# Scores of the first block formed a second time as keys by queries, with the exponential taken straight from them

**Trace summary.** How to read it: one execution, slowest core, us unless ns; L and a number is a source line. 1 busy time by engine, 2 the same in 40 slices (tenths; PEclk the granted TensorE clock), 3 DMA queues, 4 the chain that set the end, 5 groups by cost and what they waited for, 6 DMA issues and landing times.

```text
span 625.2 us, 11634 instructions; the slowest of 8 cores (611.3 to 625.2 us)
## 1 busy us (share of the span) xinstructions
PE 556.2 (89%) x4102; PEld 446.5 (71%) x4102; DVE 378.5 (61%) x830; ACT 318.1 (51%) x799; POOL 314.4 (50%) x399
## 2 busy tenths in 40 slices
PE   0899999978889999999999999897897798778997
PEld 0666766965679989877787787565784497447996
DVE  5678875767554455456655545453569568966442
ACT  2498997386342224546535535542368536853211
POOL 6543000911459999767338446022202995114994
PEclk9999999998998889899999999799899689979889
DMA  8192400396035547885776767300057438702440
GB/s 237 39 206 52 136 2 3 110 236 211 1 97 168 168 157 208 231 219 164 197 196 177 191 173 184 119 2 1 17 148 225 153 102 225 214 1 68 160 143 34
DMA packets 37960, 84.00 MB, mean 134 GB/s; under 512 B 4240, under 2 KB 19216, under 8 KB 37904
## 3 DMA queue, kind: packets, MB, share of 16 engines
q1 hardware_dynamic: 37904, 83.28, 47.0%
HBM read 70.15 MB, written 13.11 MB: 133 GB/s over the span
## 4 chain that ended last, share of the span: by engine, by line
PE 71%; DVE 12%; DMA 7%; issue 4%; ACT 4%; SPq 1%; ACTq 0%; DVEq 0%
PE in L419 11%; PE in L420 10%; PE in L421 10%; PE turn L1432 8%; PE mix L1467 7%; PE score L1416 5%; PE score L1404 3%; PE in L1467 3%; DMA q_stack<-scratch_q_l 2%; PE score L419 2%; PE score L421 2%; PE score L420 2%; DMA scratch_q_l<-chunk_parts 2%; PE in L1432 2%; DVE score L1115 1%
## 5 line engine op out<-in xcount | busy, mean ns | idle before, releaser
L812 POOL TENSOR_TENSOR w_low<-w_raw,w_high 128x256 fp32r<-128x256 f32 x336 | 253.0, 786 | 90.0 <-DVE w_high L1017 85.9
L807 POOL TENSOR_SCALAR w_high<-w_raw 128x1024 fp32r<-128x1024 f32 (+1 forms) x50 | 50.0, 1001 | 203.4 <-PE in L421 121.5
L895 ACT ACTIVATE probs<-score,neg_max 128x512 f32<-128x512 f32 x128 | 89.1, 697 | 35.7 <-DVE neg_max L1106 34.7
L1432 PE MATMUL turn<-ident,probs 128*128 128x128 f32 x560 | 89.6, 285 | 12.1 <-ACT probs L895 11.8
L1432 PEld LDWEIGHTS turn<-ident,probs 128*128 128x128 f32 x560 | 70.9, 146 | 28.8 <-ACT probs L895 16.3
L1106 DVE TENSOR_REDUCE neg_max<-score 128x1 f32<-128x512 f32 x128 | 84.2, 680 | 3.8 <-PE score L1416 3.5
L905 ACT ACTIVATE turned<-turn 128x512 f32<-128x512 f32 x105 | 62.6, 596 | 42.7 <-PE turn L1432 42.6
L1467 PE MATMUL mix<-turned,v 128*32 128x128 f32 (+2 forms) x608 | 57.7, 357 | 3.6 <-issue 2.2
L895 ACT ACTIVATE probs<-probs,neg_max 128x256 f32<-128x256 f32 x96 | 47.9, 501 | 19.9 <-DVE neg_max L1118 19.9
L1416 PE MATMUL score<-k_stack,q_stack 128*128 128x512 f32 x128 | 46.1, 445 | 2.6 <-DMA q_stack<-scratch_q_l 2.6
L419 PE MATMUL in<-c_high,w_high 128*128 128x256 f32 (+1 forms) x100 | 30.3, 303 | 14.2 <-DVE c_low L1021 14.2
(11 more groups left out here) (184 smaller groups left out, 1392.8 us busy)
## 6 DMA issues: line engine op xcount, KB each, us to landing
w_raw<-in_weights SPq DMA_DIRECT2D x83, 512.0 KB, 5.5
k_stack<-scratch_k_l SPq DMA_DIRECT2D x14, 512.0 KB, 7.4
scratch_k_l<-chunk_parts SPq DMA_DIRECT2D x8, 512.0 KB, 4.2
scratch_q_l<-chunk_parts SPq DMA_DIRECT2D x8, 512.0 KB, 4.7
q_stack<-scratch_q_l SPq DMA_DIRECT2D x14, 256.0 KB, 6.6
k_stack<-scratch_k_l SPq DMA_DIRECT2D x24, 128.0 KB, 4.4
k_stack<-scratch_k_l3c SPq DMA_DIRECT2D x16, 128.0 KB, 3.4
bias_row<-in_bias_rows SPq DMA_DIRECT2D x5, 256.0 KB, 5.6
```

Source lines behind the costliest of these rows:

```text
L807: nc.gpsimd.tensor_scalar(high, src, 1.0, 1.0, ALU.mult, ALU.mult).then_inc(w_high, 1)
L812: ins = nc.gpsimd.tensor_tensor(low[:, at_part], src[:, at_part], raw(high)[:, at_part], ALU.subtract)
L895: ins = nc.scalar.activation(probs[:, u % PROB_SLOTS, e * st.keys:(e + 1) * st.keys], src[:, e * st.keys:(e + 1) * st.keys], ACT.Exp, scal ...
L1432: ins = nc.tensor.transpose(turn_bank(st, i)[:, a:a + P], probs[:, u % PROB_SLOTS, b:b + P], ident[:, :])
```

**Old kernel.**

- time, median of 2 runs: 622.38 us (620.79 to 623.96)
- the profiled execution's own time: 627.08 us
- its span on the slowest core: 625.2 us (other cores from 611.3)
- PE busy: 556.2 us, 89%
- DVE busy: 378.5 us, 61%
- ACT busy: 318.1 us, 51%
- POOL busy: 314.4 us, 50%
- chain that ended last: PE 71%, DVE 12%, DMA 7%
- `L0` units: from about 26 us to 98 us of the span, `out` from 107 us

**Computes.**

```python
q = Wq @ query          # (256, 512) -> 16 heads x 16 x 512
k = Wk @ context
v = Wv @ context
attn = einsum('bhdi,bhdj->bhij', q, k) * D ** -0.5
attn = softmax(attn, axis=-1)
out  = einsum('bhij,bhdj->bhdi', attn, v).reshape(B, 256, 512)
return Wo @ out + bo[None, :, None] + query
```

**Patch.** In `L0` the steps score, soft, turn, copy, mix, sums, take, keep, keeplow are replaced by those of `quads_plan`. `max` forms the same 128 x 512 scores, from which VectorE takes the maximum only. `row` turns the four maxima columns of a head, split in high and low, into two rows by four products with the identity; `rowtake` (ScalarE and VectorE in turn) copies these 2 x 512 into two free rows of the head's queries, against which the keys hold ones. `key`, 11 steps behind `max`, forms 128 keys by 512 queries, the maximum already subtracted, and ScalarE writes exp of it to `turned`. `sum` multiplies four heads at once with [values | ones], 32 columns each, 512 queries wide. `join`, `swap`, `divide`, `keepq`, `lowq` bring values and sums of 8 heads together, divide and split, twice in all. The stacks hold three products (high high, high low, low high) where there were four. GpSimd sets three tiles, and a fourth part once 16 key units are formed.

```diff
-KEPT_BY_DVE = {"l0": (4, 2), "l1": (2, 0), "l2": (4, 2), "l3s": (32, 3), "l3c": (32, 3)}
+KEPT_BY_DVE = {"l1": (2, 0), "l2": (4, 2), "l3s": (32, 3), "l3c": (32, 3)}
+KEY_LAG = 11
+ROW_LAG = 2
+OUT_LAG = 2
+QUAD = 16
+def key_unit(r):
+    g, r = divmod(r, QUAD)
+    if r < 8:
+        return g, r // 4, r % 4
+    return g, 2 + r % 2, (r - 8) // 2
+def last_key_unit(g, j):
+    return QUAD * g + 9 + 2 * j
+def quads_plan(inserts):
...
+    for p in range(L0.units):
+        put(p, ("max", L0, p))
+    for h in range(HEADS):
+        put(4 * h + 3 + ROW_LAG, ("row", L0, h))
+        put(4 * h + 4 + ROW_LAG, ("rowtake", L0, h))
+    for r in range(L0.units):
+        put(r + KEY_LAG, ("key", L0, r))
+    for g in range(4):
+        for j in range(4):
+            put(last_key_unit(g, j) + KEY_LAG + OUT_LAG, ("sum", L0, 4 * g + j))
+        end = last_key_unit(g, 3) + KEY_LAG + OUT_LAG
+        put(end + 1, ("join", L0, g))
+        if g % 2:
+            for lag, kind in enumerate(("swap", "divide", "keepq", "lowq")):
+                put(end + 2 + lag, (kind, L0, g // 2))
...
-    plan += units_plan(L0, {2: [("v", L0, 1)] + chunk("k", L0, 1) + chunk("q", L0, 1) + [("cload", L1, 0)],
-                            20: [("csplit", L1, 0), ("spread", L1, 0)], 40: [("keymask", L1, 0)]})
+    plan += quads_plan({1: chunk("k", L0, 1), 4: chunk("q", L0, 1), 8: [("v", L0, 1), ("cload", L1, 0)],
+                        24: [("csplit", L1, 0), ("spread", L1, 0)], 40: [("keymask", L1, 0)]})
...
# ScalarE
+                    elif kind == "rowtake" and i % 2 == 0:
...
+                        nc.scalar.activation(q_head(g, t)[rows, :], ps_rows[rows, :], ACT.Copy).then_inc(rows_act, 1)
+                    elif kind == "key":
...
+                        nc.scalar.activation(turned[:, key_slot(t, j), :], ps_turn[i % 2][:, :], ACT.Exp).then_inc(key_exped, 1)
+                    elif kind == "join" and i % 2 == 0:
...
+                        for e in range(2):
+                            ins = nc.scalar.activation(joined[e], ps_mix[:, :], ACT.Identity, scale=halfmask[:, e:e + 1])
...
# VectorE
+                    elif kind == "max":
...
+                        nc.vector.tensor_reduce(head_max[:, h % 2, i % 4:i % 4 + 1], ps_score[i % 2][:, :], AX.X, ALU.max, negate=True
+                                                ).then_inc(head_maxed, 1)
+                        if i % 4 == 3:
...
+                            parts = row_parts[:, h % 2, :, :]
+                            linked(nc.vector.tensor_copy(parts[:, :, 0], head_max[:, h % 2, :]))
+                            nc.vector.tensor_tensor(raw(parts[:, :, 1]), head_max[:, h % 2, :], raw(parts[:, :, 0]), ALU.subtract
+                                                    ).then_inc(rows_split, 1)
...
+                    elif kind == "divide":
+                        dve.wait_ge(swapped, i + 1)
+                        bank = swap_bank(i)[:, :]
+                        linked(nc.vector.reciprocal(bank, bank))
+                        nc.vector.tensor_tensor(bank, heads_mix, bank, ALU.mult).then_inc(divided, 1)
...
# TensorE
+                    elif kind == "max":
...
+                        if i >= 2:
+                            pe.wait_ge(head_maxed, i - 1)
+                        a = t * COLS
+                        nc.tensor.matmul(ps_score[i % 2][:, :], q_head(g, t)[:, tile * P:(tile + 1) * P], k_stack[:, c, a:a + COLS],
+                                         start=True, stop=True).then_inc(head_scored, 1)
+                    elif kind == "row":
...
+                        pe.wait_ge(rows_split, i + 1)
+                        for tile in range(4):
+                            ins = nc.tensor.matmul(ps_rows[64 * e:64 * e + 2, tile * P:(tile + 1) * P], raw(row_parts[:, i % 2, tile, :]),
+                                                   ident[:, :], start=True, stop=True)
+                        ins.then_inc(rows_turned, 1)
+                    elif kind == "key":
...
+                        if i >= 2:
+                            pe.wait_ge(key_exped, i - 1)
+                        a = t * COLS
+                        nc.tensor.matmul(ps_turn[i % 2][:, :], k_stack[:, g // 2, a + j * P:a + (j + 1) * P], q_head(g, t),
+                                         start=True, stop=True).then_inc(key_scored, 1)
+                    elif kind == "sum":
...
+                        for t in range(4):
+                            a = j * 512 + (8 * (g // 2) + 2 * t + g % 2) * 32
+                            ins = nc.tensor.matmul(ps_mix[32 * t:32 * t + 32, :], v_sb[:, a:a + 32], turned[:, key_slot(t, j), :],
+                                                   start=j == 0, stop=j == 3)
+                        ins.then_inc(quad_mixed, 1)
+                    elif kind == "swap":
...
+                        nc.tensor.matmul(swap_bank(i)[:, :], swap[:, :], heads_sum, start=True, stop=True).then_inc(swapped, 1)
```

More of the change, by code:

```diff
@@ L182, in units_plan, with key_slot, put @@
     return plan + [step for _, step in sorted(end, key=lambda pair: pair[0])]
+KEY_LAG = 11
[7 more added lines that the diff above has]
+    return g, 2 + r % 2, (r - 8) // 2
+def key_slot(t, j):
+    return 4 * t + j if t < 2 else 8 + 2 * (j % 2) + t - 2
+def last_key_unit(g, j):
+    return QUAD * g + 9 + 2 * j
+def quads_plan(inserts):
+    due = {}
+    def put(p, step):
+        due.setdefault(p, []).append(step)
+    for p in range(L0.units):
[13 more added lines that the diff above has]
+                put(end + 2 + lag, (kind, L0, g // 2))
+    plan = []
+    for p in range(max(due) + 1):
+        plan += due.pop(p, []) + inserts.get(p, [])
+    return plan
 def chunk(kind, st, i):
@@ L343 @@
         USERS.append(((_kind, _st.name, _i), "y"))
-    elif _kind == "v" and _st.head_dim == 32:
+    elif _kind == "v" and _st is not L2:
         USERS.append(((_kind, _st.name, _i), "act"))
@@ L368 @@
 for _n, _st in enumerate(ATTENTIONS):
-    UNIT0[_st.name] = sum(s.units for s in ATTENTIONS[:_n])
-    MIX0[_st.name] = sum(s.mixes for s in ATTENTIONS[:_n])
-    PART0[_st.name] = sum(s.mixes * s.per_tile for s in ATTENTIONS[:_n])
+    UNIT0[_st.name] = sum(s.units for s in ATTENTIONS[1:_n])
+    MIX0[_st.name] = sum(s.mixes for s in ATTENTIONS[1:_n])
+    PART0[_st.name] = sum(s.mixes * s.per_tile for s in ATTENTIONS[1:_n])
 CHUNK = {(kind, st.name, i): n for n, (kind, st, i) in enumerate(s for s in PLAN if s[0] in ("q", "k"))}
@@ L387 @@
 KEPT = []
-for _st in ATTENTIONS:
+for _st in ATTENTIONS[1:]:
     for _i in range(_st.units):
@@ L440, in program @@
         ident, ones = sb("ident", [P, P]), sb("ones", [P, P])
+        swap, halfmask, key_ones = sb("swap", [P, P]), sb("halfmask", [P, 2]), sb("key_ones", [P, 1])
+        head_max, row_parts = sb("head_max", [P, 2, 4]), sb("row_parts", [P, 2, 4, 2], F32R)
         col = sb("cols", [P, N_COLS])
@@ L476, in program @@
         ps_xt, ps_scaled = ps_score[0:2], ps_turn
+        ps_rows = ps_score[2]
         scratch = {(kind, name, i): nc.dram_tensor(f"scratch_{kind}_{name}_{i}",
@@ L590, in second_stack_count @@
         def second_stack_count(which, st, c):
-            late = 16 * 8 if which == "q" and c % 2 == 1 else 0
             upto = ATTENTIONS[:ATTENTIONS.index(st) + 1]
-            return late + 16 * 4 * sum(s.head_dim == 32 and (which, s.name, c % 2) not in SPREAD for s in upto)
+            return 16 * 4 * sum(s.head_dim == 32 and (which, s.name, c % 2) not in SPREAD for s in upto)
         def spread_banks(st):
@@ L660, in load_row, with stack_queries @@
                     sp.dma_start(bias_row[:, r % 2, :], t["bias_rows"][r].partition_broadcast(P)).then_inc(row_loaded, 16)
[L662 to L668, removed]
+                def stack_queries(dst, src, e, first, heads, done):
+                    for n, part in enumerate((0, 0, 1)):
+                        a = 64 * e + 2 + 16 * n
+                        sp.dma_start(raw(dst[a:a + 16, :]).rearrange("r (j n) -> r j n", j=heads),
+                                     src[:, part, :].rearrange("(j e r) n -> e r j n", e=2, r=16)[e][:, first:first + heads, :]
+                                     ).then_inc(done, 16)
                 def stack(kind, st, c):
@@ L679, in stack @@
                         before = UNIT0[st.name] - (1 - c) * ATTENTIONS[ATTENTIONS.index(st) - 1].chunk_units
[L680 to L686, removed]
+                    if st is L1:
+                        sp.wait_ge(key_scored, L0.units)
+                    if st is L0:
+                        sp.wait_ge(stacks_set, 3)
+                    elif before > 0:
                         sp.wait_ge(scored, before)
@@ L743, in _ @@
                         waiting.append((kind, st, i))
-                    elif waiting and kind in ("v", "score"):
+                    elif waiting and kind in ("v", "score", "max"):
                         stack(*waiting.pop())
-                    if (kind, st, i) == ("score", L0, L0.chunk_units):
```

(103 more changed lines are left out.)

94 lines of the change are left out of this document (72 added, 22 removed).

**Effect.** The kernel now needs 4.0% more time.

The changed kernel takes 649.7 us (median of 11 runs, 646.6 to 652.0) where the kernel before takes 623.3 us (10 runs): ratio 1.0404, 95% interval 1.0366 to 1.0443. It is slower by 26 us; 615 us had been forecast. The two profiled executions differ by less, 646.84 against 627.08 us, so the trace can place about 20 us of it: the one before is near the top of its kernel's runs (620.8 to 627.8 us), the one after near the bottom of its own. Some executions run with part of the cores at a lower granted clock and take longer; a ratio compares only the others, and a kernel that left too few of them has none.

A forecast was written before the change was run, and what follows sets the result against it. TensorE stays the limit, VectorE close behind. Saving 15 us in the units, less 8 given back (5 fill and tail, 2 end, 1 ahead of the first unit), takes 7 us off 622.4: 615 us, range 602 to 628.

The forecast's parts named there:

- the lag of the keys: Keys come 11 steps behind, so a fill with TensorE partly idle and a tail paced by ScalarE; about 5 us lost.
- a longer end: Between last units and `out`: join, swap, reciprocal, multiply, split on 512 columns in series; 2 us longer than 9.0 us.
- ahead of the first unit: Before the units start: wider key copies and masks cost 1 us.
- The saving in the units: First block's units: TensorE needs about 0.98 us each instead of 1.22; 64 x 0.24 = 15 us, all on the path.
- the four products that turn a head's maxima into rows: TensorE, per unit: one small product with the identity, about 0.13 us, a quarter of the turns.
- the products with the values: TensorE, per unit: columns streamed against the values halve, from 0.35 us for eight products to 0.17 us.
- The way to the other side: Waits around each head's row products stall TensorE 0.4 us a unit, taking the saving; 632 us, no separate chance given.
- The exponential without row sum: ScalarE, per unit: one exponential remains, about 0.61 us if it costs what a copy does.
- the eight scores of a head: TensorE, per unit: a second score is added, each score taking 0.34 us.
- the maxima: VectorE, per unit: a maximum at 0.68 us; with a share of splitting and row copies about 0.85 us.
- The copies of the turned probabilities: Units: the change removes the turns' copies, at 608 ns, from ScalarE and VectorE.

**Why the prediction was wrong.**

The prediction gave 615 us in a range of 602 to 628, 7 us faster: 15 us saved in the units because TensorE would need 0.98 us for one instead of 1.22, and 8 us given back, 5 for the lag of the keys, 2 for a longer end and 1 ahead of the first unit. The kernel took 649.7 us against 623.3, ratio 1.040 (1.037 to 1.044).

**The main cause: bringing eight heads together and dividing them, for which the sum had 2 us, cost 15.6 us, where the stage grew by 20.0.** The stage of the first block (first score to output product) took 82.8 us before and 102.8 after. With join, swap and divide left out, and the results so undivided, it took 87.1, and the kernel's ratio to the one before fell from 1.040 to 1.008. The prediction saw this work only as a longer end. Two parts of that step failed.
- The middle was missing. The join and the division happen twice, and the first time VectorE's maxima of later heads stand behind them in its order. One reciprocal of 128 x 512 took 3.36 us, and TensorE, with two score banks and both full, waited 3.04 us for the next maximum. ScalarE's joins held up the exponentials in the same way, with a wait of up to 1.8 us on TensorE.
- The size was wrong at the end. From the last head's row products to the output product took 17.3 to 20.9 us by the core, and 11.2 us without join, swap and divide. The reciprocal had no price of its own in the sum; it took 3.36 us, a multiplication of the same bank 0.70 us. With both reciprocals cut to 8 of their 512 columns the stage was 6.7 us shorter.

The Trainium skill, in "VectorE: DVE Perf Modes", section "First, the fixed hardware budget", says that the reciprocal is an iterative division with a repeat count of 8 in VectorE's pipe. The trace agrees that it is a multiple: 3.36 us against 0.70, 4.8 times.

**The saving in the units, put at 15 us, was nothing.** Both prices were off. A unit before was priced at 1.22 us from one stretch between two scores; over eight units it is 9.18 us, 1.15 each. A unit after was priced at 0.98 us; without joins and divisions 16 units took 18.71 us, 1.17 each. The mis-sized terms: the four products that turn a head's maxima into rows were priced like transposes (0.53 us) and took 0.96 us, 0.24 a unit; the products with the values, priced at 0.17 us a unit because their columns would halve, took 0.25. The columns don't halve: 512 instructions of 128 columns became 128 of 512. Both kinds are plain f32 products, two instructions each in the trace, where a transpose is one, and the trace of before shows that too: the "eight value products" of a unit are four in the program. With 0.24 and 0.25 in place of 0.13 and 0.17 the forecast's own sum gives 1.17 us. That it meets the measured mean so well is partly luck: the products with the values run in only half of the heads, which then took 5.4 us, while the others took about 4 us, more than their products need. With one row product of four, and without join, swap and divide, the stage took 80.9 us and the ratio to the kernel before was 0.994: only with most of both costs taken away does the changed kernel come out ahead, by 0.6%.

The Trainium skill, in "TensorE: Matmul & The Clock Gate", section "Terms", says that transpose mode is 4 times faster for FP32. The trace agrees in direction: four turns of 128 columns 0.53 us from start to start, four f32 products of 128 columns, against 2 columns of maxima each, 0.96 us, 1.8 times.

**The way to the other side was near in place, not in cause, and its time was added up wrong.** It said that waits around a head's row products would stall TensorE 0.4 us a unit, 632 us. By the forecast's own terms that is 25.6 us of stalls against 15 saved, and with 8 given back 641 us. The row products cost by their length: TensorE waited for the split maxima at most once in the stage, 1.2 us at the longest of the eight cores, and taking three of four of the products away gave 5.4 us of the stage.

**What held.** The exponential without row sum took 0.595 us against 0.61 forecast, the eight scores of a head 0.31 us each from start to start against 0.34, and the maxima 0.686 us. The work ahead of the first score grew by 0.7 us in the median of the cores, against 1. The lag of the keys, at 5 us, was about right: without join, swap and divide the way from the last score for the maxima to the output product took 13.2 us, 6.0 more than before. The copies of the turned probabilities did leave ScalarE, which had made 48 of the 64 (three quarters, not two thirds) and was then idle for more than half of the stage; but the added work went to TensorE and VectorE.

**A loss that the prediction did not name, on part of the cores.** In the stage before, TensorE's granted clock was 1.00 on all cores. After, it fell to 1.2 GHz in the stretches with the waits, for 15.6 to 19.2 us of the stage on three cores and 4.9 to 11.7 us on five; TensorE was idle for about as long on all of them (16.5 to 17.9 us), but the stage took 105.0 to 107.2 us on the three and 100.9 to 103.1 on the five. With idle transposes in the gaps seven cores stayed at 1.00 and all took 100.1 to 102.8 us. So the clock cost 1.9 us in the median of the cores and, core by core, 4.0 to 5.4 us on the three, and the time of the kernel is that of its slowest core. Without joins and divisions the clock stayed at 1.00 on all cores: this loss hangs on the same cause.

**What stays open.** The trace places about 20 us of the 26 us between the medians; the two profiled executions differ by 19.8 us, so the rest is not in them. What holds the heads without products with the values at about 4 us is not settled. VectorE's maxima alone don't: with three of four row products gone as well, seven of nine such heads of core 7 became 0.64 to 0.67 us shorter, nearly all of the work taken away. No run changed the lag of the keys by itself. The runs with a part left out were made on chips on which the kernel before took 641.6 us, not 623.3, and was not traced; a stage of 87.1 or 80.9 us against 82.8 before is a comparison across chips.

**What to carry to other kernels.**

Price the step that finishes a group as its engine will run it, in order, and ask what stands behind it there: a division that is off the data path of the next group is on its critical path when both go through one queue with two banks between. Take the length of a unit from a whole period of the loop, not from one gap, and price an f32 product from an f32 product, not from a transpose of the same size. Freeing the engine that is nearly bound (ScalarE, here) brings nothing while the one that is bound gets as much work as it loses. And read a loss of clock on every core: the median moved by 1.9 us, the longest stage of a core by 4.4.

**What the runs showed of the hardware.**

- The reciprocal of a 128 x 512 f32 bank in PSUM took 3.36 us on VectorE, and 0.21 us for 128 x 8; a multiplication of the whole bank took 0.70 us.
- A copy of 2 x 512 out of PSUM took about as long as an operation on 128 x 512: 0.68 us on VectorE for 2 partitions, 0.69 us for a reduction over 128; on ScalarE 0.585 us against 0.595 for an exponential over 128.
- Idle transposes in TensorE's gaps kept the granted clock at 1.00 through the stage on seven of eight cores; on the slowest core two stretches of 13.0 and 14.8 us had stood at 0.74 and 0.77 without them.
- The same stage, with TensorE idle for 17.3 and 17.9 us of it, took 100.9 us on a core whose clock was at 1.2 GHz for 5.6 us of it and 107.2 us on one where it was for 17.4 us.
- A plain f32 product shows as two TensorE instructions, a transpose as one: four products of 128 columns took 0.96 us from start to start, four transposes 0.53 us.
